# Attention scores and row maxima in 64-row TensorE groups, with a key stack without zero halves

## The edit

The key stack loses its zero halves: the two heads of a pair lie in rows 0 to 63 and 64 to 127, as in the query stack, and each product reads 64 rows of both. In `scores` the two masks (128 rows) come first, then the two products of 64 rows, in the two halves of the rows. In `max_group` the products of a group read the 64 rows of their half, and the list of groups takes the two halves in turn. The masks stay matmuls of 128 rows. The clearing of the zero halves and its semaphore are gone.

```diff
-MAX_GROUPS = [(qt, h0, n) for qt, n in ((0, 4), (1, 2), (2, 1), (3, 1)) for h0 in range(0, 8, n)]
+MAX_GROUPS = [(qt, h0 + 4 * half, n) for qt, n in ((0, 4), (1, 2), (2, 1), (3, 1)) for h0 in range(0, 4, n)
+              for half in range(2)]
...
-        self.k_stack = sb("k_stack", [P, NB, 2, PAIRS, T], BF16)
+        self.k_stack = sb("k_stack", [P, NB, PAIRS, T], BF16)
...
+            banks = [W.s_ps[:, 2 * (g % 2) + half, :] for half in range(2)]
             for half in range(2):
-                bank = W.s_ps[:, 2 * (g % 2) + half, :]
-
-                mm(bank[:, 0:P], W.causal[:, :], W.ident16[:, :], start=True, stop=False,
-                   skip_group_check=True)
-                last = mm(bank[:, 0:T - kt * P],
-                          A.k_stack[:, cur, half, pair, kt * P:(kt + 1) * P],
-                          A.q_stack[:, cur, pair, kt * P:T], start=False, stop=True, skip_group_check=True)
+                mm(banks[half][:, 0:P], W.causal[:, :], W.ident16[:, :], start=True, stop=False, skip_group_check=True)
+            for half in range(2):
+                rows = slice(64 * half, 64 * half + 64)
+                last = mm(banks[half][:, 0:T - kt * P],
+                          A.k_stack[rows, cur, pair, kt * P:(kt + 1) * P],
+                          A.q_stack[rows, cur, pair, kt * P:T], start=False, stop=True, skip_group_check=True)
             last.then_inc(A.scores_full, 1)
...
+            rows = slice(64 * (h0 // 4), 64 * (h0 // 4) + 64)
             mm(bank[:, :, keys - P:keys], W.ident16[:, :],
                W.causal[:, :].unsqueeze(1).to_broadcast([P, heads, P]), start=True, stop=False,
                skip_group_check=True)
             for h in range(h0, h0 + heads):
-                half, pair = h // 4, 4 * ph + h % 4
-                last = mm(bank[:, h - h0, :], A.q_stack[:, nxt, pair, qt * P:(qt + 1) * P],
-                          A.k_stack[:, nxt, half, pair, 0:keys], start=False,
+                pair = 4 * ph + h % 4
+                last = mm(bank[:, h - h0, :], A.q_stack[rows, nxt, pair, qt * P:(qt + 1) * P],
+                          A.k_stack[rows, nxt, pair, 0:keys], start=False,
                           stop=(h == h0 + heads - 1), skip_group_check=True)
...
-                v.memset(A.k_stack[64:P, :, 0, :, :].bitcast(F32), 0.0)
-                v.memset(A.k_stack[0:64, :, 1, :, :].bitcast(F32), 0.0).then_inc(A.rows_set, 1)
...
-            if isinstance(n, int) and n == -2:
-                sp.wait_ge(A.rows_set, layer + 1)
...
-                sp.dma_start(A.k_stack[rows, new, half, :, :], W.stack_dram[1, :, half]).then_inc(A.stack_loaded, 16)
+                sp.dma_start(A.k_stack[rows, new, :, :], W.stack_dram[1, :, half]).then_inc(A.stack_loaded, 16)
```

More of the change, by code:

```diff
@@ L108, in __init__ @@
             "y_full y_ready y_stats y_var y_rstd y_normed".split())
-        (self.x_ready, self.xn_eps, self.y_eps, self.v_zeroed, self.v_set, self.rows_set, self.rows_written) = (sem(name) for name in
-            "x_ready xn_eps y_eps v_zeroed v_set rows_set rows_written".split())
+        (self.x_ready, self.xn_eps, self.y_eps, self.v_zeroed, self.v_set, self.rows_written) = (sem(name) for name in
+            "x_ready xn_eps y_eps v_zeroed v_set rows_written".split())
 def max_schedule():
@@ L568, in body @@
                 route.take_ranks(n - 3)
-            if slot == 1 and isinstance(n, int) and n == -2:
-                v.memset(A.k_stack[64:P, :, 0, :, :].bitcast(F32), 0.0)
-                v.memset(A.k_stack[0:64, :, 1, :, :].bitcast(F32), 0.0).then_inc(A.rows_set, 1)
             if slot == 2 and has(n - 2):
```

## The computation

```python
attn = jnp.einsum('bqhd,bkhd->bhqk', q, k) * scale      # D = 8, T = 512, 16 heads
causal = jnp.tril(jnp.ones((T, T), dtype=bool))
attn = jnp.where(causal, attn, -jnp.inf)
attn = jax.nn.softmax(attn, axis=-1)
out = jnp.einsum('bhqk,bkhd->bqhd', attn, v).reshape(B, T, C)
...
x = x + _layernorm(_L0_attn_ref(_layernorm(x, axis=-1), ...), axis=-1)
x = x + _layernorm(_L0_ffn_ref(_layernorm(x, axis=-1), ...), axis=-1)
x = x + _layernorm(_L1_attn_ref(_layernorm(x, axis=-1), ...), axis=-1)
x = x + _layernorm(_L1_ffn_ref(_layernorm(x, axis=-1), ...), axis=-1)
```

## Where the time went without the edit

| | |
|---|---|
| time, median of 3 (lowest to highest) | 2878.29 us (2874.03 to 2881.54) |
| profiled execution, span | 2908.9 us |
| TensorE matmul busy | 2058.9 us (71%) |
| TensorE weight load busy | 1322.7 us (45%) |
| VectorE busy | 1942.3 us (67%) |
| ScalarE busy | 1283.7 us (44%) |
| GpSimd busy | 1256.3 us (43%) |
| chain that ended last | PE 34%, DVE 25%, issue 18%, POOL 9%, DMA 5% |

### Its profile

One profiled execution on the slowest core, in us unless ns is written; L12 is line 12 of the kernel. 1 busy time (PEld: TensorE's weight loads), 2 busy tenths in 40 slices (PEclk: granted clock), 3 DMA queues, 4 the chain that ended last, 5 costly groups with the idle time before them and its releaser, 6 DMA issues.

```text
span 2908.9 us, 64066 instructions
## 1 busy us (share of the span) xinstructions
PE 2058.9 (71%) x17502; PEld 1322.7 (45%) x17686; DVE 1942.3 (67%) x6008; ACT 1283.7 (44%) x2474; POOL 1256.3 (43%) x1461
## 2 busy tenths in 40 slices
PE   2898888888878842999538887878788884488100
PEld 1444444444444422999414444444444442477100
DVE  3778877787888753444467788878888864444355
ACT  0455444455445521777305544444444453366100
POOL 1114444444454355333443344445445324422676
PEclk9899999999999965999769999999999996699555
DMA  5322233222223031222242343333423223233232
GB/s 142 87 71 68 76 85 83 65 64 65 79 78 97 15 87 35 70 69 69 68 117 73 92 104 80 83 89 92 107 78 83 82 56 96 68 96 96 82 87 79
DMA packets 232110, 233.67 MB, mean 80 GB/s; under 512 B 30668, under 2 KB 211852, under 8 KB 223596
## 3 DMA queue, kind: packets, MB, share of 16 engines
q1 hardware_dynamic: 172608, 176.55, 22.7%
q0 software_dynamic: 17088, 35.03, 4.3%
q10 hardware_dynamic: 42156, 18.91, 2.3%
HBM read 128.02 MB, written 103.42 MB: 80 GB/s over the span
## 4 chain that ended last, share of the span: by engine, by line
PE 34%; DVE 25%; issue 18%; POOL 9%; DMA 5%; ACTq 3%; ACT 3%; SPq 1%; DVEq 1%; another core or an unknown queue 0%; POOLq 0%
DVE neg_max L466 9%; PE m_ps L215 5%; PE s_ps L1343 4%; PE m_ps L1353 4%; PE o_ps L193 4%; POOL last_got_sb L1193 4%; DMA k_stack<-stack_dram 4%; PE s_ps L177 4%; PE m_ps L210 3%; PE s_ps L175 2%; DVE route_shared L905 2%; ACTq L1390 2%; PE misc L235 2%; DVE route_stats L894 1%; DVE stats L500 1%
## 5 line engine op out<-in xcount | busy, mean ns | idle before, releaser
L466 DVE TENSOR_REDUCE neg_max<-m_ps 128x1 f32<-128x384 f32 (+3 forms) x1408 | 856.4, 635 | 270.1 <-PE m_ps L215 234.9
L374 ACT ACTIVATE probs<-s_ps 128x1024 f32<-128x1024 f32 (+3 forms) x1024 | 692.8, 703 | 629.4 <-PE s_ps L177 575.3
L210 PE MATMUL m_ps<-causal_sb,ident_sb 128*128 128x128 bf16 (+2 forms) x1408 | 359.9, 256 | 297.7 <-DVE neg_max L466 213.7
L215 PE MATMUL m_ps<-k_stack,q_stack 128*128 128x128 bf16 (+3 forms) x1984 | 502.3, 310 | 0.0
L177 PE MATMUL s_ps<-q_stack,k_stack 128*128 128x384 bf16 (+3 forms) x1928 | 482.0, 302 | 0.0
L175 PE MATMUL s_ps<-ident_sb,causal_sb 128*128 128x128 bf16 x2048 | 415.9, 224 | 21.8 <-issue 13.8
L193 PE MATMUL o_ps<-probs,v_aug 128*32 128x512 f32 (+3 forms) x4096 | 388.2, 450 | 3.8 <-issue 2.0
L210 PEld LDWEIGHTS m_ps<-causal_sb,ident_sb 128*128 128x128 bf16 x1408 | 139.6, 99 | 460.2 <-DVE neg_max L466 358.7
L1180 POOL DMA_INDIRECT sorted_in<-route_rows,route_row x256 | 258.1, 1008 | 121.1 <-issue 64.4
L1375 ACT ACTIVATE x_hidden<-s_ps,x_tile_tail 128x128 f32<-128x128 f32 x828 | 244.4, 367 | 100.0 <-PE s_ps L1343 66.5
L1439 POOL COPY x_tile_w<-x_w 128x512 f32 (+1 forms) x278 | 151.9, 547 | 305.9 <-PE s_ps L1343 305.9
(11 more groups left out here) (173 smaller groups left out, 3112.1 us busy)
## 6 DMA issues: line engine op xcount, KB each, us to landing
q_stack<-stack_dram SPq DMA_DIRECT2D x64, 512.0 KB
k_stack<-stack_dram SPq DMA_DIRECT2D x64, 512.0 KB
stack_dram<-part SPq DMA_DIRECT2D x64, 384.0 KB
x_rows<-sorted_in SPq DMA_DIRECT2D x278, 64.0 KB, 1.8
sorted_out<-x_out ACTq DMA_DIRECT2D x278, 64.0 KB, 1.6
stack_dram<-part SPq DMA_DIRECT2D x64, 256.0 KB
stack_dram<-part SPq DMA_DIRECT2D x64, 128.0 KB
kept_dram<-route_shared SPq DMA_DIRECT2D x16, 256.0 KB, 2.3
```

Source lines behind the costliest of these rows:

```text
L210: mm(bank[:, :, keys - P:keys], W.ident16[:, :], W.causal[:, :].unsqueeze(1).to_broadcast([P, heads, P]), start=True, stop=False, skip_gro ...
L215: last = mm(bank[:, h - h0, :], A.q_stack[:, nxt, pair, qt * P:(qt + 1) * P], A.k_stack[:, nxt, half, pair, 0:keys], start=False, stop=(h ...
L374: do(A.probs[:, g % 4, :, 0:T - kt * P], W.s_ps[:, 2 * (g % 2):2 * (g % 2) + 2, 0:T - kt * P], ACT.Exp, scale=SCALE).then_inc(A.probs_read ...
L466: v.tensor_reduce(A.neg_max[:, ph, qt, h0:h0 + heads], W.m_ps[:, g % 2, 0:heads * (qt + 1) * P].rearrange("p (h k) -> p h k", h=heads), AX ...
```

## Measured

Change in run time: +10.3%.

The changed kernel takes 3189.41 us (median of 4, 3148.92 to 3204.07) against 2879.91 us for the kernel before, run beside it: the ratio is 1.1034, with a 95% interval of 1.0965 to 1.1102. It is slower by 10.3%, and the two medians lie about 310 us apart. One of its four executions, 3204.07 us, was over 1.5% above the fastest and is left out of the ratio. The profiled execution has a span of 3188.5 us, against 2908.9 us before, so the traces differ by 280 us: the profiled execution of the kernel before was some 29 us longer than its median. Over the whole execution the granted clock was 0.82 to 0.84 in the four executions of the changed kernel, and 0.89 to 0.90 in thirteen of the kernel before.

A forecast was written before the change was run, and what follows sets the result against it. TensorE and VectorE were taken to nearly share the bound; 13.6 us of shape changes less 4.3 saved adds 9.3 us a batch to TensorE, 6.5 after waits absorb some, over 32 batches +210 us: 3090 us, range 2940 to 3215.

The forecast's parts named there:

- The gap: Score pairs and groups of maxima: each change between 128 and 64 rows costs 0.10 us, 136 changes, 13.6 us a batch.
- the rival on the other side: Late weight load after 64 rows comes from f32 products behind semaphores; no drain, about half of 4.3 us kept: 2810 us.
- The gain from two halves side by side: Score matmuls on different 64-row halves stream side by side, saving 0.13 us in each of 32 pairs: 4.3 us a batch.
- What TensorE's idle time absorbs: Some of TensorE's 6.6 us a batch of waiting on L466 absorbs the 9.3 us growth, leaving 6.5 us a batch.

## Afterwards

### Why the prediction was right in direction and range, and 99 us short

**The outcome and its cause.** The prediction was slower, 3090 us with a range of 2940 to 3215; the kernel took 3189 against 2880 us. The changed kernel loses on two counts, both shown by runs. First, each time that the shape of TensorE's matmuls changes between 128 and 64 rows, the next matmul starts 0.10 to 0.11 us later, and the masks of 128 rows before products of 64 rows make that happen about 136 times more a batch. Second, the granted clock, 0.98 in the attention of layer 0, fell to 0.77. With the masks cut to 64 rows as well, so that the shape no longer changes there (and the masks of two halves stream side by side), the kernel took 2982 us, and 207 of the 310 us were back, with the clock still at 0.80. The kernel before with the gaps alone, made by small matmuls of 64 rows put between its masks and its products of 128 rows (152 more changes of shape a batch), took 3130 us at clock 0.97, 245 us more than without them. The two losses do not simply add up: without the gaps TensorE was idle again for 150 of 800 us, and at 0.80 the kernel took only 97 us more than the kernel before. The Trainium skill, page TensorEngine Tiling, section Key Properties, says that a change of the tiling mode drains TensorE; the traces agree, with 0.10 to 0.11 us for each change.

**The gap: right.** The prediction read 0.10 us from how late the weight load came after a matmul of 64 rows, and the changed kernel shows 0.10 to 0.11 us: a mask of 128 columns holds the product behind it back by 0.17 instead of 0.06 us. That the late load might have come from the semaphores instead, the rival on the other side, is refuted by the small matmuls of 64 rows and 16 columns, put between masks and products of 128 rows: they are bf16, wait for nothing of their own, and hold the product behind them back by 0.11 us.

**The gain from two halves side by side: the mechanism was right.** Two score products of 384 columns take 0.34 us together. The prediction put the saving at 4.3 us a batch. Of two kernels with 152 added changes of shape, the one with its scores in 64 rows took 65.4 us for a batch at clock 1.00, the one with its scores in 128 rows 67.9 us, so 2.5 us came out as time. With the scores alone in 64 rows the whole kernel took 2901 us against 2885, so that the 64 added changes ate the gain.

**What TensorE's idle time absorbs: put too small.** The prediction had TensorE's need grow by 9.3 us a batch, let some of 6.6 us of waiting absorb it, and kept 6.5 us a batch; no row gave that share. At full clock that is what the first two batches show, where little other work runs: 56.2 and 60.7 us instead of 49.7 and 55.3. In the full sweeps the growth at full clock was smaller: in layer 1 the two batches of the changed kernel at clock 1.00 took 57.5 and 60.1 us, the six of the kernel before 54.8 to 58.6 us. In layer 0, where no full batch of the changed kernel kept the clock, the kernel with maxima in 64 rows and as many changes of shape took 65.3 and 65.7 us for its batches at 1.00, against 61.3 before. TensorE had been idle for 11 us of a batch (143 of 800 us for 13 batches), not only for the 6.6 us of waits on one line, and its waits for the reduction of the maxima fell from 86.1 to 25.3 us in 800.

**The step that failed: no term for the clock.** The prediction carried rates of matmuls at 2.4 GHz through a kernel that spent 369 us of spells at 1.2 GHz in its first sweep, against 37 before. Batches of the changed kernel, as the trace times them:

```
layer 0, third batch to thirteenth    before   mean 62.7 us at clock 0.95 to 1.00
                                      changed  mean 79.2 us at clock 0.66 to 0.83
  single batches, changed             72.3 us at 0.83, 78.9 at 0.74, 81.5 at 0.71, 84.6 at 0.68
layer 1, thirteen batches             before   mean 58.7 us at clock 0.94 to 1.00
                                      changed  mean 62.8 us at clock 0.85 to 1.00
```

The eleven batches of layer 0 account for 182 of the 280 us between the traces, the thirteen of layer 1 for 53; the rest lies ahead of the first batch, in the first two and between the sweeps. How much of the 182 is clock has a lower bound, which is argued and not run. The kernel before with the gaps alone took 67.9 us for a batch of layer 0 at full clock, though it has 16 more changes of shape and no products side by side. The changed kernel would not have taken more, so at least 79.2 - 67.9 = 11.3 of the 16.5 us a batch are clock, 124 us of 182. The kernel with maxima in 64 rows, scores in 128 rows and small matmuls between masks and scores has just the changed kernel's 136 added changes and took at most 65.7 us at full clock; by it the bound is 13.5 us a batch, 149 us of 182. A straight line through the changed kernel's own batches at 0.68 and 0.83 would give about 58 us at 1.00, but the same line through two batches of that other kernel (90.1 us at 0.70, 75.2 at 0.84) gives 58 us too, where 65.3 and 65.7 were measured, so it says too little. In layer 0 the clock thus took the larger share.

That the result lies in the range is in part luck: a loss that the prediction left out was partly offset by one that it put too high.

**What lowers the clock in layer 0.** Not the gaps alone (0.97 with 152 of them added a batch), not fewer columns in a microsecond (with the maxima in 64 rows and as many columns as the kernel with gaps alone it was 0.86 against 0.97), not either part alone in 64 rows (0.98 and 0.96). In the runs it falls where products of 64 rows meet many changes of shape, and also, with few changes, where scores, maxima and masks are all in 64 rows (0.80, in 38 spells of 8.7 us on average instead of 9 of 41.0). Every kernel whose clock was below 0.96 has products of 64 rows. Where these are there, more changes of shape went with longer spells (with maxima in 64 rows, 24.7 us with 136 changes and 7.2 us with 72). The maxima, whose products leave half of the rows empty while they stream, weigh more than the scores, whose two halves run side by side (0.86 against 0.92, with 136 and 152 added changes of shape). The falls themselves are no oftener: 9 against 11. In both kernels every one of them comes in a wait of TensorE or within 1.5 us of its end; the waits were of 1.8 to 2.5 us before and are of 1.5 to 1.7 us in the changed kernel. Not every such wait brings a fall: the kernel before had 34 waits over 1.6 us in that stretch. Before, the clock was back after 3.4 us. In the changed kernel it stays down for 24 us and more, with TensorE counted busy throughout. A wait ahead of a fall in the kernel before (the single line), then one in the changed kernel:

```profile
301.26 0.23 PE L210 MATMUL m_ps<-causal_sb,ident_sb 128*128 128x128 bf16 x1 [2.27 <-DVE neg_max L466]
```

```profile
328.95 0.85 PE L194 MATMUL o_ps<-probs,v_aug 128*32 128x384 f32 x8
331.45 0.23 PE L212 MATMUL m_ps<-causal_sb,ident_sb 128*128 128x128 bf16 x1 [1.65 <-DVE neg_max L468]
331.61 0.33 PE L217 MATMUL m_ps<-k_stack,q_stack 64*128 64x384 bf16 x1
331.87 0.66 PE L237 MATMUL misc<-ident_sb,quad 128*128 128x128 f32 x4
332.37 0.28 PE L175 MATMUL s_ps<-ident_sb,causal_sb 128*128 128x128 bf16 x2
...
333.39 0.40 PE L175 MATMUL s_ps<-ident_sb,causal_sb 128*128 128x128 bf16 x2
333.72 0.29 PE L178 MATMUL s_ps<-q_stack,k_stack 64*128 64x128 bf16 x2
```

The wait of 1.65 us stands in brackets; behind it the pair of masks goes from 0.28 to 0.40 us. The Trainium skill, page TensorE: Matmul & The Clock Gate, section Why this matters for your kernels, advises against idle gaps of TensorE between bursts of matmuls, to keep its clock up. That every fall follows a wait agrees with it, though these waits, 1.5 to 2.5 us, are shorter than the gaps that it warns of. In the changed kernel the engine counted as busy for 95% of the stretch, against 82% before, and had the lower clock.

In layer 1 this does not hold as it stands: with the same scores and maxima the changed kernel had the clock at 0.93 over thirteen batches, with low spells of 8.0 us on average, and the kernel with maxima in 64 rows and 136 added changes had 0.99, where it had 0.86 in layer 0. Only with scores, maxima and masks all in 64 rows was the clock low in both layers (0.80 and 0.84). So something that differs between the layers has a part in it, and no run took that apart. Which property of the work brings the clock back stays open, and so does the exact split of the 310 us, since no run of the changed kernel kept the full clock through the middle of layer 0.

### What to carry to other kernels

Cutting matmuls to half of the rows pays only if everything between them keeps that shape: count the changes of shape, at 0.10 to 0.11 us each here, before counting the columns saved, and cut the masks with the products. A product that fills 64 rows alone, with nothing in the other half, saves no time (a product of 512 columns took 0.39 us in 64 rows and 0.38 in 128) and can cost the clock: with many changes of shape it was 0.86 in layer 0 with the maxima in 64 rows, and 0.97 with zeros in the other half. When TensorE is near its limit, read the granted clock by stretches and the length of its low spells, and give the clock a term of its own in the range, on the slow side.

### What the runs showed of the hardware that was not expected

The engine's busy share does not tell its clock: 759.6 of 800 us busy at 0.77, against 657.4 of 800 at 0.98. From the kernel before to the changed one the low spells differ in length and not in number: 11 of 3.4 us against 9 of 41.0 us on average; with masks of 64 rows too they are 38 of 8.7 us. The changed kernel's same scores and maxima go with long spells in one layer and short ones (8.0 us on average) in the other. And two changes that cost 16 us (scores in 64 rows) and 128 us (maxima in 64 rows) by themselves cost 310 together.
